# Attention without softmax on eight cores: values in two passes with compensated second parts, a ring of six key parts, a third sine buffer

**Profiler page.** One profiled execution on the slowest core, in us unless ns is written; L12 is line 12 of the kernel. 1 busy time (PEld: TensorE's weight loads), 2 busy tenths in 40 slices (PEclk: granted clock), 3 DMA queues, 4 the chain that ended last, 5 costly groups with the idle time before them and its releaser, 6 DMA issues.

```text
span 3029.4 us, 49962 instructions; the slowest of 8 cores (3013.7 to 3029.4 us)
## 1 busy us (share of the span) xinstructions
PE 2847.1 (94%) x17995; PEld 1431.6 (47%) x18080; DVE 2030.1 (67%) x1851; ACT 1667.5 (55%) x2000; POOL 237.1 (8%) x158
## 2 busy tenths in 40 slices
PE   3899999997999999999999999999999999999999
PEld 1344444443545555555555555544444444444444
DVE  5766668885989899899999999887741321321321
ACT  5644434445989899899999999843310310310310
POOL 0032113321000000000000000063000000000000
PEclk9789999998999999999999999999999999999999
DMA  7357887755222221212010101156531221221200
GB/s 247 112 163 204 236 230 221 220 164 123 64 64 64 64 64 47 71 46 49 24 50 22 50 22 41 31 182 195 163 109 42 71 83 42 70 84 42 70 28 28
DMA packets 185757, 295.36 MB, mean 97 GB/s; under 512 B 14240, under 2 KB 121760, under 8 KB 184880
## 3 DMA queue, kind: packets, MB, share of 16 engines
q1 hardware_dynamic: 185520, 292.16, 32.3%
HBM read 219.75 MB, written 72.36 MB: 96 GB/s over the span
## 4 chain that ended last, share of the span: by engine, by line
PE 57%; DVE 17%; ACT 8%; DMA 6%; issue 5%; DVEq 4%; SPq 2%; POOL 0%; ACTq 0%; POOLq 0%
PE psa L833 15%; DVE LO L1087 12%; PE psa L707 10%; PE psa L697 8%; PE psa L806 7%; PE psa L805 6%; ACT SIN L1316 6%; PE psa L673 3%; PE psa L675 3%; PE psa L666 2%; PE psa L668 2%; DMA NATP<-wproj 1%; DMA v_d<-VHL 1%; DVEq L985 1%; PE psa L811 1%
## 5 line engine op out<-in xcount | busy, mean ns | idle before, releaser
L1087 DVE TENSOR_TENSOR LO<-SIN 128x3072 bf16<-128x3072 f32 x342 | 1133.8, 3350 | 99.2 <-ACT SIN L1316 81.0
L1316 ACT ACTIVATE SIN<-psa,wk 128x1024 f32<-128x1024 f32 x1024 | 1064.6, 1114 | 102.7 <-DVE LO L1087 72.7
L697 PE MATMUL psa<-QS,KS 128*64 128x512 f16 x4096 | 548.5, 382 | 84.4 <-ACT SIN L1316 70.0
L707 PE MATMUL psa<-SIN,VS 128*64 128x512 bf16 x4096 | 534.4, 391 | 0.0
L833 PE MATMUL psa<-TPJb,R 128*128 128x512 bf16 x1883 | 417.7, 379 | 1.9
L697 PEld LDWEIGHTS psa<-QS,KS 128*64 128x64 f16 x4096 | 244.8, 109 | 324.7 <-issue 215.7
L806 PE MATMUL psa<-X2T,TFC 128*128 128x512 bf16 x1021 | 386.6, 379 | 3.0 <-DVE RT L1156 0.6
L805 PE MATMUL psa<-X2T,TFC 128*128 128x512 bf16 x982 | 372.0, 379 | 0.7 <-DMA TFC<-tfc_d 0.5
L707 PEld LDWEIGHTS psa<-SIN,VS 128*64 128x64 bf16 x4096 | 277.8, 109 | 183.9 <-issue 5.2
L673 PE MATMUL psa<-XP,W 128*128 128x512 f16 x768 | 306.1, 399 | 9.4 <-DVE W L945 9.0
L675 PE MATMUL psa<-XP,W 128*128 128x512 f16 x768 | 306.1, 399 | 0.0
(11 more groups left out here) (128 smaller groups left out, 2385.8 us busy)
## 6 DMA issues: line engine op xcount, KB each, us to landing
TFC<-tfc_d SPq DMA_DIRECT2D x32, 1024.0 KB, 5.5
NAT<-wfc SPq DMA_DIRECT2D x32, 512.0 KB, 5.6
k_d<-HL SPq DMA_DIRECT2D x64, 256.0 KB, 4.1
v_d<-VHL SPq DMA_DIRECT2D x32, 512.0 KB, 5.9
TC<-wfcT SPq DMA_DIRECT2D x64, 256.0 KB, 4.6
KS<-k_d SPq DMA_DIRECT2D x64, 256.0 KB, 4.7
VS<-v_d SPq DMA_DIRECT2D x32, 512.0 KB, 6.3
NATP<-wproj SPq DMA_DIRECT2D x32, 512.0 KB, 8.1
```

What stands on the lines that cost most here:

```text
L697: last = pe.matmul(PS[2 * (s % 3) + hh][half * 64:(half + 1) * 64, :], lhsT=KS[pc % 2][:, c:c + 64], rhs=QS[u % 2][:, hh * 512:(hh + 1) * ...
L707: return pe.matmul(PS[6 + u % 2][hh * 64:(hh + 1) * 64, :], lhsT=v_st(u // 4 % 2, kt, 1 if i == 1 else 0, hh), rhs=rhs, start=(kt == 0 and ...
L1087: ve.tensor_tensor(LO[g % 2][:, 0:n], SIN[g % 2][:, 0:n], sin_hi(g, 0, n), ALU.subtract).then_inc(s_lo, 1)
L1316: ac.activation(out=SIN[s // 3 % 2][:, (s % 3) * 1024:(s % 3 + 1) * 1024], in_=PSA[:, (s % 3) * 1024:(s % 3 + 1) * 1024], func=AF.Sin, sca ...
```

**Timings so far.**

| what | before |
|---|---|
| median of 3 runs | 3036.07 us (3031.64 to 3041.96) |
| profiled execution, its own time | 3031.16 us |
| its span (slowest core) | 3029.4 us |
| TensorE matmul busy | 2847.1 us, 94% |
| VectorE busy | 2030.1 us, 67% |
| ScalarE busy | 1667.5 us, 55% |
| GpSimd busy | 237.1 us, 8% |
| granted TensorE clock, mean of the core | 0.979 |

**Reference program.**

```python
x = x + attn(_layernorm(x))
def attn(x):
    Q, K, V = proj(Wq, bq), proj(Wk, bk), proj(Wv, bv)
    logits = jnp.einsum('bhqd,bhkd->bhqk', Q, K) / scale      # scale = 8
    attn = jnp.sin(30.0 * logits)
    out = jnp.einsum('bhqk,bhkd->bhqd', attn, V)
    return out_heads_joined @ Wo.T + bo
x = x + ffn(_layernorm(x))    # relu squared between two ternary matmuls
```

**Patch.** The sine is kept whole by two value passes in place of three. V is scaled by 256/15, and its first part is a float16 of V/LAMV; its second part is (V - 16 x first part), made on VectorE two groups later instead of on GpSimd. The second part of the sine is float16 of (sine - 15/16 x high part), by a factor in VectorE's operation. High sine x first part of V plus second part of the sine x second part of V then replaces the three products (the output's eviction carries the factor 15/16). K and V come in parts of 1024 keys in a ring of six slots, where two whole sets stood; the space goes to a third SIN buffer. Two loads of TFC are issued later, after the attention.

```diff
+CAV = 15.0 / 16.0
+LCAV = 16.0
+LAMV = 256.0 / 15.0
...
-    v_d = dscr("v_d", [8, 128, 32, 256], BF16)
+    v_d = dscr("v_d", [8, 128, 32, 256], F16)
...
-    KS = [at(f"KS{s}", 32768 + 32768 * s, [128, 8192], F16) for s in range(2)]
-    VS = [at(f"VS{s}", 49152 + 32768 * s, [128, 8192], BF16) for s in range(2)]
-    QS = ring("QS", 98304, 2, 1024, F16, 2)
-    SIN = ring("SIN", 102400, 2, 3072, F32, 4)
-    LO = ring("LO", 126976, 2, 3072, BF16, 2)
-    TA = at("TA", 139264, [128, 512], F32)
+
+    KS = [at(f"KS{c}", 32768 + 8192 * c, [128, 2048], F16) for c in range(6)]
+    VS = [at(f"VS{c}", 36864 + 8192 * c, [128, 2048], F16) for c in range(6)]
+    SIN = ring("SIN", 81920, 3, 3072, F32, 4)
+    LO = ring("LO", 118784, 2, 3072, F16, 2)
+    QS = ring("QS", 131072, 2, 1024, F16, 2)
+    TA = at("TA", 135168, [128, 512], F32)
...
             def load_k(pc, p):
-                s = pc % 2
+                c = 4 * pc + p
+                if c >= 6:
+                    q, r = (c - 6) // 4, (c - 6) % 4
+                    sp.wait_ge(s_pv, 128 * q + 96 + 8 * (r + 1))
                 for part in range(2):
                     src = k_d[pc, :, part, p * 1024:(p + 1) * 1024]
-                    dst = KS[s][part * 64:(part + 1) * 64, :].rearrange("p (h t) -> p h t", t=4096)
-                    sp.dma_start(out=dst[:, :, p * 1024:(p + 1) * 1024],
-                                 in_=src.rearrange("(h p) t -> p h t", p=64)).then_inc(s_kv[s][p], 16)
+                    sp.dma_start(out=KS[c % 6][part * 64:(part + 1) * 64, :]
+                                 .rearrange("p (h t) -> p h t", t=1024),
+                                 in_=src.rearrange("(h p) t -> p h t", p=64)).then_inc(s_kv[c % 6], 16)
 
             def load_v(pc, p):
-                s = pc % 2
-                sp.dma_start(out=VS[s][:, p * 2048:(p + 1) * 2048],
-                             in_=v_d[pc, :, p * 8:(p + 1) * 8, :].rearrange("p k e -> p (k e)")
-                             ).then_inc(s_kv[s][p], 16)
+                c = 4 * pc + p
+                sp.dma_start(out=VS[c % 6], in_=v_d[pc, :, p * 8:(p + 1) * 8, :].rearrange("p k e -> p (k e)")
+                             ).then_inc(s_kv[c % 6], 16)
 
...
-                if pc < 7:
-                    if qt == 0 and pc >= 1:
-                        sp.wait_ge(s_pv, 128 * pc)
-                    load_k(pc + 1, qt)
-                    load_v(pc + 1, qt)
                 if u < 16:
                     load_natp(2 * u)
                     load_natp(2 * u + 1)
+                if qt == 3 and pc < 7:
+                    for p in (2, 3):
+                        load_k(pc + 1, p)
+                        load_v(pc + 1, p)
+                if qt == 0 and pc < 7:
+                    for p in (0, 1):
+                        load_k(pc + 1, p)
+                        load_v(pc + 1, p)
...
             load_xb(2)
-            load_tfc(0)
-            load_tfc(1)
             sp.wait_ge(s_pv, 1024)
             sp.dma_start(out=BO, in_=bo_h).then_inc(s_bo, 16)
             load_pr(PR1)
             load_pj(0)
             load_pj(1)
+            load_tfc(0)
+            load_tfc(1)
...
                 c = (s % 3) * 1024 + hh * 512
-                rhs = LO[g % 2][:, c:c + 512] if i == 2 else sin_hi(g, c, c + 512)
+                rhs = LO[g % 2][:, c:c + 512] if i == 1 else sin_hi(g, c, c + 512)
                 return pe.matmul(PS[6 + u % 2][hh * 64:(hh + 1) * 64, :],
-                                 lhsT=v_st(u // 4 % 2, kt, 1 if i == 1 else 0, hh), rhs=rhs,
-                                 start=(kt == 0 and i == 0), stop=(kt == 31 and i == 2),
+                                 lhsT=v_st(u // 4, kt, i, hh), rhs=rhs,
+                                 start=(kt == 0 and i == 0), stop=(kt == 31 and i == 1),
                                  tile_position=(0, 64 * hh))
 
             def group_steps(g):
@@ -717,15 +733,14 @@
                     if s % 32 == 0 and s >= 64:
                         pe.wait_ge(s_oev, s // 32 - 1)
                     pe.wait_ge(s_sin, s + 1)
-                    for i in range(2):
-                        for hh in range(2):
-                            value_pass(s, i, hh)
+                    for hh in range(2):
+                        value_pass(s, 0, hh)
 
             def values_low(g):
                 pe.wait_ge(s_lo, g + 1)
                 for s in group_steps(g):
-                    value_pass(s, 2, 0)
-                    value_pass(s, 2, 1).then_inc(s_pv, 1)
+                    value_pass(s, 1, 0)
+                    value_pass(s, 1, 1).then_inc(s_pv, 1)
...
+            def v_low(n):
+                ve.wait_ge(s_vhi, n + 1)
+                ve.scalar_tensor_tensor(vhl(n // 2, n % 2, 1), vhl(n // 2, n % 2, 0), -LCAV,
+                                        TV[n % 2].rearrange("p (c e) -> p c e", e=128),
+                                        ALU.mult, ALU.add).then_inc(s_vlo, 1)
...
+                if i >= 2 and group(i - 2)[1] == "v":
+                    v_low(v_before(i - 2))
...
-                ve.tensor_tensor(LO[g % 2][:, 0:n], SIN[g % 2][:, 0:n], sin_hi(g, 0, n),
-                                 ALU.subtract).then_inc(s_lo, 1)
+                ve.scalar_tensor_tensor(LO[g % 2][:, 0:n], sin_hi(g, 0, n), -CAV, SIN[g % 3][:, 0:n],
+                                        ALU.mult, ALU.add).then_inc(s_lo, 1)
...
-                              func=AF.Identity, scale=1.0).then_inc(s_vhi, 1)
+                              func=AF.Identity, scale=1.0 / LAMV).then_inc(s_vhi, 1)
...
-                              scale=2.0 ** -12).then_inc(s_oev, 1)
+                              scale=CAV * 2.0 ** -12).then_inc(s_oev, 1)
...
-                if s >= 6 and s % 3 == 0:
-                    ac.wait_ge(s_lo, s // 3 - 1)
-                ac.activation(out=SIN[s // 3 % 2][:, (s % 3) * 1024:(s % 3 + 1) * 1024],
+                if s >= 9 and s % 3 == 0:
+                    ac.wait_ge(s_lo, s // 3 - 2)
+                ac.activation(out=SIN[s // 3 % 3][:, (s % 3) * 1024:(s % 3 + 1) * 1024],
...
-                if kind == "v":
-                    n = v_before(i)
-                    gp.wait_ge(s_vhi, n + 1)
-                    gp.tensor_tensor(vhl(n // 2, n % 2, 1), TV[n % 2].rearrange("p (c e) -> p c e", e=128),
-                                     vhl(n // 2, n % 2, 0), ALU.subtract).then_inc(s_vlo, 1)
```

More of the change, by code:

```diff
@@ L147, in build_nc @@
     TV = ring("TV", 178176, 2, 512, F32, 4)
-    VHL = ring("VHL", 182272, 2, 2048, BF16, 2)
+    VHL = ring("VHL", 182272, 2, 2048, F16, 2)
     TC = ring("TC", 190464, 2, 512, F32, 4)
@@ L261, in sin_hi, with k_st, v_st @@
     def sin_hi(g, a, b):
[L262 to L266, removed]
+        return SIN[g % 3].bitcast(BF16).rearrange("p (n two) -> p n two", two=2)[:, a:b, 1]
+    def k_st(pc, kt, hh, half):
+        c = hh * 1024 + kt % 8 * 128 + half * 64
+        return KS[(4 * pc + kt // 8) % 6][:, c:c + 64]
+    def v_st(pc, kt, hl, hh):
+        c = kt % 8 * 256 + hl * 128 + hh * 64
+        return VS[(4 * pc + kt // 8) % 6][:, c:c + 64]
     sem = nc.alloc_semaphore
@@ L280, in build_nc @@
     s_w = [sem(f"s_w{i}") for i in range(2)]
-    s_kv = [[sem(f"s_kv{s}_{i}") for i in range(4)] for s in range(2)]
+    s_kv = [sem(f"s_kv{i}") for i in range(6)]
     s_q = [sem(f"s_q{i}") for i in range(2)]
@@ L443, in _ @@
                     store_qk(i - 1)
-                if 2 <= i <= NG + 1 and group(i - 2)[1] == "v" and v_before(i - 2) % 2 == 1:
-                    store_v(v_before(i - 2) // 2)
+                if 3 <= i <= NG + 2 and group(i - 3)[1] == "v" and v_before(i - 3) % 2 == 1:
+                    store_v(v_before(i - 3) // 2)
                 for j in range(NT):
@@ L458, in _ @@
                         sp.wait_ge(s_vst[r], 16 * 14)
+                    sp.wait_ge(s_x2, 64)
                     load_q(0)
@@ L690, in scores @@
                 if qt == 0 and kt % 8 == 0:
-                    pe.wait_ge(s_kv[pc % 2][kt // 8], 48 * (pc // 2 + 1))
+                    c = 4 * pc + kt // 8
+                    pe.wait_ge(s_kv[c % 6], 48 * (c // 6 + 1))
                 if s >= 3:
@@ L695, in scores @@
                     for half in range(2):
-                        c = hh * 4096 + kt * 128 + half * 64
                         last = pe.matmul(PS[2 * (s % 3) + hh][half * 64:(half + 1) * 64, :],
-                                         lhsT=KS[pc % 2][:, c:c + 64],
+                                         lhsT=k_st(pc, kt, hh, half),
                                          rhs=QS[u % 2][:, hh * 512:(hh + 1) * 512],
@@ L921, in w_scales @@
                     ve.drain()
-                    f = LAM if i == 0 else 1.0
+                    f = (LAM, 1.0, LAMV)[i]
                     ve.scalar_tensor_tensor(alpha(i), sig(i), f / KF / 16384.0, wmax(i),
@@ L928, in w_scales @@
                     else:
-                        last = ve.tensor_scalar(BV, BV, sig(2), None, ALU.mult)
```

(3 more changed lines are left out.)

**Predicted.** VectorE and ScalarE were taken to bound the attention once TensorE had eight matmuls a step: 49 us gained, less 6 for what stays above the floor and 7 for the projections, is 36 us, so 3000 us, range 2978 to 3028.

**After the run.** Change in run time: -3.2%.

The change makes the kernel 3.2% faster: 2937.3 us median (2935.47 to 2941.43, 4 runs) against 3033.86 us of the kernel before (3030.48 to 3041.96, 4 runs), ratio 0.968, 95% interval 0.9657 to 0.9703. That is 97 us; 36 us were forecast.

The account below looks back on a forecast made before the run.

Parts of the forecast that it names:

- the floor: Attention: VectorE and ScalarE needs bound a step at 1.16 us in the first half, 1.14, rather 1.15, in the second.
- The pace before: Attention of the kernel before: 1.24 us a step from 1000 to 1200 us, 1.17 from 1500 to 1800; about 1.23 and 1.17 used.
- the 49 us: Attention: gain from reaching the lower step times, 512 x 0.07 + 512 x 0.025 = 49 us.
- the 6 us taken off: Attention: 6 us deducted from the gain for what stays above the floor despite the third sine buffer.
- That removes TensorE as a limit.: Attention: eight instead of ten matmuls take TensorE from 1.13 to 0.91 us a step; VectorE and ScalarE remain limits.
- I charge 7 us: Projections: VectorE takes over 64 operations, 48 us, loses a 22.9 us wait for GpSimd; TensorE sets the pace; cost 7 us.
- The ring costs nothing.: Key parts in the attention have 8 steps or more to land, so their ring of slots adds no time.
- The forecast way to a slower kernel: VectorE's three-operand form takes 5% longer, 57 us, and added projection work delays TensorE: about 3050 us; chance of slower 0.11.

**Why the prediction was wrong.**

**The main cause.** The forecast was faster, by 36 us; the kernel got 97 us faster. The third sine buffer is what let the rest count. With the change whole but two sine buffers the kernel took 3021.8 us, with three 2937.3 us. With one value pass left out of the kernel before, and nothing else, it took 3027.2 us against 3032.5 us, 4 to 5 us less. As lengths of the attention (single cores; the kernel before varied from 1233.5 to 1242.5 us over its eight, the others by 2 us at most): 1242.5 us before; 1225.7 us with the NATP loads (weights that ScalarE sums during the attention) issued ahead of the key loads; 1186.8 us with the whole change, third buffer too, and a third value pass put back; 1142.0 us with two passes. So the buffer gave 39 us with three passes and 84 us with two, the pass left out gave 45 us with three buffers and nothing (0.2 us, with all other parts of the change) with two, and the order of the loads gave 8 to 17 us. The 39 us hold the key ring and VectorE's factor as well; no run isolates those, but with two buffers they and the pass left out made only the 0.2 us together.

**How two buffers held the loop.** ScalarE may write a SIN buffer again only when VectorE has made the second part of the group in it. With two buffers one turn of a buffer is three sines, 3.12 us, 0.17 us until VectorE starts, its 3.36 us, and 0.10 us until the next sine: 6.75 us in the traces of the kernel before and of the whole change with two buffers alike. Two groups pass in a turn, so 1.125 us a step; VectorE by itself would need 2 x 3.27 = 6.54 us. TensorE is not in this chain, which is why ten matmuls or eight made no difference. The turn costs time in two ways. Evenly, 0.21 us a turn. And since the loop has nothing in hand, other work on ScalarE becomes a stop of VectorE that is never made good: the evictions 9.4 us in 300 us of the second half, about 1.2 us in each 32 steps; the 32 NATP sums with their reads, 1.26 us each and 40 us in all, make the first half 25 us longer than the second (625.4 and 600.6 us). Shortening the sums by 25.7 us took 24 us off the attention; what is left of them fits into the 0.35 us and more that ScalarE has idle in a turn. With a third buffer a turn has 3 x 3.27 = 9.81 us for the same 6.75 us of work, and both losses go: VectorE's recorded waits for sines are 67.6 us with two buffers and 11.1 us with three, which is 56.5 of the 84 us; the other 27 us are of the size of the even loss.

**What failed in the prediction: the floor, "3356 ns, 1.119 us a step", 1.16 us in the first half and 1.145 in the second.** That the loop would come down to what VectorE and ScalarE need, and that the third buffer helps it there, was right. The terms of the sum were off, and the buffer had no price of its own.

- *The floor was set too high.* VectorE's share was the mean duration of its operation, 3356 ns, taken as the time from one to the next; ScalarE's was its busy time per sine in a trace full of stops, 1.04 us. Measured: 1.108 us a step in the second half, where VectorE is never idle, and 1.124 in the first. Busy time per operation gives VectorE's pace only in the kernel after (1119.8/342 = 3.27 us); before, with VectorE stopping and starting again, it was 1133.8/342 = 3.32 us. Durations of successive operations overlap: ScalarE's sixteen sines stand in 16.41 us, 1.02 us from start to start at a duration of 1.12 us, and in the timeline two of VectorE's operations of 3.36 us stand in 6.63 us, so one starts 3.27 us after the other. This agrees with the Trainium skill, "Vector Engine (DVE) Microarchitecture Reference", section "Measured stream behaviour on trn2", which gives 1.0417 ns per column and about 75 ns per instruction after overlap; an estimate from that page is 3275 ns for 3072 columns. 1024 steps at the forecast floor are 1180 us and were 1142 us: 38 us, most of the miss.
- *The pace before was taken as too fast.* Two windows (1.24 and 1.17 us a step) were made into 1.23 and 1.17, 1229 us in all. The attention had taken 1242.5 us, 1.213 us a step: from 800 to 1300 us the pace was 500 x 10 / 3993 = 1.252 us, since only one of the four waits for NATP, with its stretch of half clock, lay in the window from 1000 to 1200 us that was read. 14 us.
- With the 49 us that the forecast added up for the attention, 49 + 38 + 14 = 101 us, against 100.5 measured. So the 6 us taken off for a loop that stays above its floor did not appear: from 1500 to 1800 us VectorE was busy for 300.00 of 300 us. Nor did the 7 us charged for the projections.

**"That removes TensorE as a limit."** Right for the kernel after: TensorE is 86% busy there and the third pass put back made it the limit of the second half again at 1.130 us a step, as the forecast 1.13 had it. But as a reading of the kernel before it was wrong: its being 97% busy from 1500 to 1800 us was no sign that it set the pace. With a fifth of its matmuls left out, and nothing else changed, the loop did the same 256 steps in 300 us. Removing TensorE's work brought the gain only because the third buffer came with it, and the forecast did not separate the two.

**"I charge 7 us" for the projections.** VectorE did take over the 64 operations (778 ns each), but the attention began at 710.8 to 723.9 us on the eight cores, 713.7 to 722.1 us before: no difference. VectorE's busy time from 100 to 700 us rose only from 442.8 to 451.1 us for 50 us of operations taken over, since others became shorter: the multiplication by the norm's rows fell from 941 to 782 ns a piece, a conversion from float32 (64 times) from 602 to 498 ns.

**"The ring costs nothing."** Right: no wait for key or value parts appears in the attention after. What the forecast passed over is the order of the queue. Key loads, and at the start of a pair of heads a wait for the previous pair's end, stood before the NATP loads; the new order puts NATP first, which is worth 10 us of the kernel by itself (3022.1 against 3032.5 us).

**The forecast way to a slower kernel**, a three-operand form 5% dearer, did not come: 3342 against 3356 ns.

**What to carry to other kernels.**

Where three engines pass tiles round in rings and all show 90% and more, work out one turn of each ring (the holders' times one after the other) and compare it with the number of buffers times the slowest engine's period; if nothing is left over, other work on these engines is lost almost in full beyond what fits into their own idle time, and one more buffer can be worth more than less work on the busiest engine. Reckon the floor from start to start in a stretch where operations follow each other without a wait, not from durations, nor from busy time per operation where the engine keeps stopping. An in-order queue that waits for a late event should have the urgent loads in front of that wait.

**What the runs showed of the hardware.**

- TensorE's clock fell to its lower level, 1.2 GHz (0.52 granted over 6 us), after a stop of 3.71 us. In the attention of the kernel after it stops about 400 times, for 2.2 us at most, and is 86% busy, and the granted clock is 1.00 in the windows from 800 to 1300 and from 1500 to 1800 us. The Trainium skill, "TensorE: Matmul & The Clock Gate", section "Why this matters for your kernels", also asks for no long idle gaps between bursts of matmuls; this trace agrees, and shows that many short ones did no harm.
- An operation of VectorE with two inputs in SBUF took longer beside one of GpSimd. In the kernel before, the multiplication of two float32 tiles of 128x512 took 685 ns on average in the 46 of 64 that no GpSimd operation overlapped; the 18 that one overlapped took 1595 ns. After, with 64 of GpSimd's 120 operations in the projections gone (237.1 us busy before, 159.0 us after), 58 took 685 ns and 6 took 1725 ns, which is the fall of the mean from 941 to 782 ns. The Trainium skill, "SBUF — State Buffer", section "SBUF: two separate sides", says that a VectorE operation with two SBUF inputs and a GpSimd operation that reads SBUF exclude each other on a shared port pair. This trace agrees. One such meeting in it:

```profile
479.61 5.86 POOL L1391 TENSOR_TENSOR XT<-XT,BC 128x512 f32<-128x512 f32 x4
484.26 1.75 DVE L875 TENSOR_TENSOR XT<-XT,BC 128x512 f32<-128x512 f32 x1
```
